# A gated cross-attention and FFN layer on one core: the third FFN weight is transposed behind the last projection and split by GpSimd, and the product stage works by PSUM banks

**Profile.** How to read it: one execution, slowest core, us unless ns; L and a number is a source line. 1 busy time by engine, 2 the same in 40 slices (tenths; PEclk the granted TensorE clock), 3 DMA queues, 4 the chain that set the end, 5 groups by cost and what they waited for, 6 DMA issues and landing times.

```text
span 439.1 us, 6840 instructions
## 1 busy us (share of the span) xinstructions
PE 428.5 (98%) x2432; PEld 296.8 (68%) x2432; DVE 335.9 (76%) x641; ACT 291.3 (66%) x380; POOL 115.2 (26%) x123
## 2 busy tenths in 40 slices
PE   6899999999999999999999999999999999999997
PEld 5888888999988898444444444444444444888886
DVE  6686669667574686864446799999888889997784
ACT  4687468577647353853334899995687778977750
POOL 1158444475759551000000213342000000000000
PEclk9999999999999999999999999999999999999999
DMA  7960002000200200200000000000000001334442
GB/s 233 321 199 1 0 2 96 2 1 2 96 1 0 97 1 6 91 0 0 0 0 1 0 0 1 0 0 1 0 0 0 0 0 40 109 126 138 143 143 73
DMA packets 20673, 21.14 MB, mean 48 GB/s; under 512 B 825, under 2 KB 20392, under 8 KB 20648
## 3 DMA queue, kind: packets, MB, share of 16 engines
q1 hardware_dynamic: 20628, 20.82, 15.1%
q10 hardware_dynamic: 20, 0.00, 0.0%
HBM read 12.43 MB, written 8.39 MB: 47 GB/s over the span
## 4 chain that ended last, share of the span: by engine, by line
PE 62%; issue 17%; DVE 13%; ACT 6%; POOL 0%; POOLq 0%; DVEq 0%; ACTq 0%
PE ps L795 13%; PE ps L760 9%; PE ps L568 5%; PE ps L765 5%; PE ps L580 5%; PE ps L586 5%; PE ps L582 5%; DVE cols L1501 5%; PE ps L549 4%; DVE hid L1517 2%; ACT hid L1058 2%; PE ps L535 2%; PE ps L558 1%; PE ps L625 1%; PE ps L617 1%
## 5 line engine op out<-in xcount | busy, mean ns | idle before, releaser
L760 PE MATMUL ps<-xh,wuh 128*128 128x512 f16 x192 | 72.8, 379 | 0.9 <-DVE gq L1540 0.9
L760 PE MATMUL ps<-xh,wul 128*128 128x512 f16 x192 | 72.8, 379 | 0.0
L765 PE MATMUL ps<-xl,wuh 128*128 128x512 f16 x192 | 57.1, 379 | 0.0
L1480 DVE TENSOR_REDUCE cols<-hid x10 | 22.9, 2286 | 24.5 <-ACT hid L1035 24.5
L795 PE MATMUL ps<-wdh,oh 128*128 128x256 f16 x168 | 37.4, 273 | 0.0
L795 PE MATMUL ps<-wdl,oh 128*128 128x256 f16 x168 | 37.4, 273 | 0.0
L1035 ACT ACTIVATE hid<-ps 128x2048 f32 x10 | 18.7, 1875 | 27.7 <-PE ps L765 27.7
L486 POOL PARTITION_ALL_REDUCE cols<-cols x4 | 1.5, 366 | 134.5 <-DVE cols L1438 128.6
L760 PE MATMUL ps<-xh,wgh 128*128 128x512 f16 x96 | 36.4, 379 | 0.0
L760 PE MATMUL ps<-xh,wgl 128*128 128x512 f16 x96 | 36.4, 379 | 0.0
L760 PEld LDWEIGHTS ps<-xh,wuh 128*128 (+1 forms) x192 | 18.8, 98 | 24.2 <-issue 1.9
(11 more groups left out here) (235 smaller groups left out, 1024.5 us busy)
## 6 DMA issues: line engine op xcount, KB each, us to landing
x_scratch<-xa SPq DMA_DIRECT2D x4, 1024.0 KB, 4.4
xo<-x_scratch SPq DMA_DIRECT2D x16, 256.0 KB, 2.8
out_dram<-xo SPq DMA_DIRECT2D x15, 256.0 KB, 2.4
xa<-in_x SPq DMA_DIRECT2D x3, 1024.0 KB, 12.9
xa<-in_x SPq DMA_DIRECT2D x4, 256.0 KB, 4.1
wv<-in_L_xattn_W_qv SPq DMA_DIRECT2D x1, 1024.0 KB, 8.6
wr<-in_L_ffn_w_gate SPq DMA_DIRECT2D x1, 768.0 KB, 10.2
wr<-in_L_ffn_w_up SPq DMA_DIRECT2D x1, 768.0 KB, 11.5
```

The source lines that it names most:

```text
L760: pe.matmul(ps[hf][:, q, :], w_[:, d, ds(k * P, P)], xh[:, d, n], start=d == 0 and w_ is wh, stop=False)
L765: mm = pe.matmul(ps[hf][:, q, :], wh[:, d, ds(k * P, P)], xl[:, d, n], start=False, stop=d == KD - 1)
L1480: dve.tensor_reduce(gmx[:, ds(k * 2 + hf, 1)], unit(hid, k, hf), AX.X, ALU.max, apply_absolute_value=True).then_inc(gm_done, 1)
```

**Timings so far.**

| | us |
|---|---|
| median of three runs | 439.55 (439.47 to 439.56) |
| the profiled execution: its time | 440.99 |
| its span in the trace | 439.1 |
| PE busy | 428.5 (98%) |
| DVE busy | 335.9 (76%) |
| ACT busy | 291.3 (66%) |
| POOL busy | 115.2 (26%) |

**Task.**

```python
def act_qdq(x):
    scale = jnp.maximum(jnp.max(jnp.abs(x)) / qmax, 1e-12)      # qmax = 32767
    return jnp.clip(jnp.round(x / scale), -qmax - 1.0, qmax) * scale

def ffn(x, w_gate, w_up, w_down):                               # 256 -> 768 -> 256
    x = act_qdq(x)
    up = act_qdq(x @ lpbq_dequant(w_up).T)
    gate = act_qdq(x @ lpbq_dequant(w_gate).T)
    sig = fixed_qdq_u16(jax.nn.sigmoid(gate))
    gate = act_qdq(gate * sig)
    o = act_qdq(gate * up)
    return o @ lpbq_dequant(w_down).T

x = x + tanh(g_xattn[0]) * xattn(layernorm(x), ctx, w_sim, b_sim, W_qv, b_qv)
x = x + tanh(g_ffn[0]) * ffn(layernorm(x), w_gate, w_up, w_down)
```

**Patch.**

- The three transposes of the third weight (w_down) move out of the tile pipeline's iteration 21 to just behind the last projection, where six of seven filling matmuls (keep_warm) go. ACT copies each transposed part, whole, to a new float32 buffer wdt, and GpSimd makes the high and the low half from it in the gate stage. DVE no longer takes part. wdt uses the bytes of h, which the hidden values of unit 10 take later.
- Behind the matmul for the maximum of y stand 8 filling matmuls instead of 10. PE waits for 6 weight parts before the gate stage and for the rest before the down stage.
- In the product stage PE signals every bank of every unit. From unit 2 on ACT takes the absolute value bank by bank (four instructions in place of one), and DVE multiplies the sign in two halves of 1024, the first once two banks are ready.

```diff
+    h_home = list(a)
     h = place(a, "h", [P, 2, TB, D], F32)
+    wdt = place(h_home, "wdt", [P, 3, 2 * D], F32)
...
-        TURN_AT = {19: (0, 1, 2), 20: (3, 4, 5), 21: (6, 7, 8)}
+        TURN_AT = {19: (0, 1, 2), 20: (3, 4, 5)}
...
+            pool.wait_ge(xq_rdy, NC)
+            pool.wait_ge(wth_rdy, 9)
+            for q in range(3):
+                w_ = pool.tensor_copy(w_part(2, q, 0), wdt[:, q])
+            w_.then_inc(wn_rdy, 1)
+            pool.wait_ge(wn_rdy, 4)
+            for q in range(3):
+                w_ = pool.tensor_tensor(w_part(2, q, 1), wdt[:, q], w_part(2, q, 0), ALU.subtract)
+            w_.then_inc(wt_rdy, 1)
             over_all(1)
...
             pe.wait_ge(x1_rdy, L)
-            keep_warm(7)
+            for i in range(6, 9):
+                turn_w(i)
+            keep_warm(1)
             turn_y_last(0)
             keep_warm(2)
             turn_y_last(1)
...
-            keep_warm(10)
+            keep_warm(8)
+            pe.wait_ge(wth_rdy, 9)
...
-                        hidden_unit(k, hf, wh, wl, done, first)
+                        hidden_unit(k, hf, wh, wl, done, first, bank0_ps)
...
-            pe.wait_ge(wt_rdy, 9)
+            pe.wait_ge(wt_rdy, 6)
...
-            hidden(wuh, wul, 2 * KF, False, ubank_ps, ubank0_ps)
+            hidden(wuh, wul, 2 * KF, False, ubank_ps, ubank_ps)
...
             pe.wait_ge(half_free[0], 3 * KF + 1)
+            pe.wait_ge(wt_rdy, 7)
...
+            def turned_down(q):
+
+                act.wait_ge(wt_ps, 7 + q)
+                act.activation(wdt[:, q], w_banks[q], ACT.Copy).then_inc(wth_rdy, 1)
+
             def turned_y_last():
                 norm_y_last(0)
+                turned_down(0)
                 norm_y_last(1)
                 for t in range(2):
+                    if t == 1:
+                        turned_down(1)
                     act.wait_ge(l_yT_ps, t + 1)
...
                 y_.then_inc(yT_rdy, 1)
+                turned_down(2)
...
             def up_int(k, hf):
-                act.wait_ge(unit_ps, 2 * NU + k * 2 + hf + 1)
-                plain(act)
-                act.activation(au[:, hf, :], ps_half(hf), ACT.Abs, scale=c_cu).then_inc(au_rdy, 1)
+
+                for q in range(4):
+                    if q < 3:
+                        act.wait_ge(ubank_ps, k * 6 + 3 * hf + q + 1)
+                    else:
+                        act.wait_ge(unit_ps, 2 * NU + k * 2 + hf + 1)
+                    if not isinstance(k, int):
+                        plain(act)
+                    a_ = act.activation(au[:, hf, bank_of(q)], ps[hf][:, q, :], ACT.Abs, scale=c_cu)
+                    if q % 2:
+                        a_.then_inc(aubank_rdy if q == 1 else au_rdy, 1)
...
-            weight_part(8)
             dve.wait_ge(ym_ps, 1)
...
             def product_sign(u):
 
                 k, hf = u // 2, u % 2
+                if u < 2:
...
+                for part in range(2):
+                    at = hf * HALF + part * HALF // 2
+                    g_ = gq[:, k, at:at + HALF // 2]
+                    dve.wait_ge(aubank_rdy if part == 0 else au_rdy, u - 1 if part == 0 else u + 1)
+                    i_ = dve.tensor_tensor(g_.bitcast(BF16), g_, ps[hf][:, 2 * part:2 * part + 2, :].rearrange("p a n -> p (a n)"),
+                                           ALU.mult)
+                i_.then_inc(half_free[hf], 1)
```

More of the change, by code:

```diff
@@ L256, in build @@
         half_free = [sem("half0_free"), sem("half1_free")]
-        gbank_ps, ubank0_ps, ubank_ps, aubank_rdy = map(sem, ("gbank_ps", "ubank0_ps", "ubank_ps", "aubank_rdy"))
+        gbank_ps, ubank_ps, aubank_rdy = map(sem, ("gbank_ps", "ubank_ps", "aubank_rdy"))
         gqv_rdy, gqa_rdy, gqp_rdy, sqv_rdy, sqp_rdy = map(sem, ("gqv_rdy", "gqa_rdy", "gqp_rdy", "sqv_rdy", "sqp_rdy"))
@@ L1036, in _ @@
             act.preload_act_table(ACT.Sigmoid)
+            act.wait_ge(wt_rdy, 7)
             act.wait_ge(gm_done, NU - 1)
@@ L1097, in _ @@
                     up_int(k, hf)
[L1098 to L1107, removed]
+            for hf in range(2):
+                product_int(KF - 1, hf)
+                up_int(KF - 1, hf)
             def gate_sign(c):
@@ L1430, in _ @@
                 for i in TURN_AT.get(m, ()):
-                    if i < 8:
-                        weight_part(i)
+                    weight_part(i)
             last_y()
@@ L1537, in product_sign @@
                 k, hf = u // 2, u % 2
-                g_ = gq[:, k, hf * HALF:(hf + 1) * HALF]
-                dve.wait_ge(au_rdy, u + 1)
-                dve.tensor_tensor(g_.bitcast(BF16), g_, ps_half(hf), ALU.mult).then_inc(half_free[hf], 1)
+                if u < 2:
+                    g_ = gq[:, k, hf * HALF:(hf + 1) * HALF]
+                    dve.wait_ge(au_rdy, u + 1)
+                    dve.tensor_tensor(g_.bitcast(BF16), g_, ps_half(hf), ALU.mult).then_inc(half_free[hf], 1)
+                    return
+                for part in range(2):
[5 more added lines that the diff above has]
+                i_.then_inc(half_free[hf], 1)
             def product_max(u):
@@ L1552, in last_product_max @@
                 dve.wait_ge(pq_rdy, NU)
-                dve.wait_ge(aubank_rdy if part == 0 else au_rdy, 2 if part == 0 else NU)
-                if part == 1:
-                    dve.wait_ge(aubank_rdy, 3)
+                dve.wait_ge(aubank_rdy if part == 0 else au_rdy, NU - 2 if part == 0 else NU)
                 dve.tensor_tensor_reduce(half_of(hid, NU - 1)[:, n], pq[1][:, n], au[:, 1, n], 1.0, 0.0,
```

**Outcome.** Change in run time: -0.28%.

| | before | after |
|---|---|---|
| median of 12 runs each, us | 439.45 (438.58 to 441.07) | 438.17 (436.99 to 439.98) |
| ratio | | 0.9972, 95% interval 0.9962 to 0.9983 |
| the profiled execution: its time | 440.99 | 438.24 |
| its span | 439.1 | 436.3 |
| PE busy | 428.5 | 424.8 |

The kernel became faster by 0.28%, that is 1.23 us of 439.45, with an interval from 0.75 to 1.67 us; the two medians in the table differ by 1.28 us. The median after, 438.17 us, stands 0.03 us under the lower end of the forecast's range, 438.2; the forecast had started from 439.55 us, the median of three runs, and the ratio applied to that gives 438.3 us. Times in the traces are us from the start of the span.

A forecast was written before the change was run, and what follows sets the result against it. It took a chain of waits through DVE, POOL and ACT to bound the attention's end, and PE the gate and down stages; 0.25 + 0.4 = 0.65 us less gave 438.9 us, range 438.2 to 439.5.

The forecast's parts named there:

- within 0.2%: Whole kernel: the outcome that its time changes by no more than 0.2% either way; chance 0.60.
- faster by more: Whole kernel: the outcome that it becomes faster by over 0.2%; chance 0.33.
- The 12 transposes that leave PE at the end of the attention are worth nothing: End of attention: 1.47 us of transposes stand behind the matmuls releasing tile 14's residual, so the chain does not shorten; counted nothing.
- The rival that would have had the chain shorten with PE: End of attention: the last tile's chain does shorten with PE's, time near 437.8 us; no chance of its own given.
- Two fills fewer are worth 0.25 us and not the 0.43 us that they last: Gate stage start: 0.43 us earlier by the fills, but DVE has xl only at 180.39, leaving about 0.25 us.
- The product stage keeps its pace by banks, and gains at its end alone: Product stage: PE keeps its pace; DVE's last maximum, ending at 370.64, could end about 1 us sooner.
- the feared way to a slower kernel: Product stage: ACT, with four waits and instructions per unit, falls behind PE; 1.5 us gives 440.5 us; slower in all: 0.07.
- The gain at the start of the down stage is capped by the 24 fills: Before the down stage: PE runs 24 fills and waited only 0.42 us for DVE, so about 0.4 us is gained.

**Why the prediction was right in the main and short in its size.**

The change made the kernel faster by 1.23 us (0.75 to 1.67) in the timed runs. Two seams cause it, and the traces show 0.24 us at the start of the gate stage and 0.59 us at the start of the down stage, together 0.83 us. The larger part, 0.59 us, comes from the product stage by banks, the smaller from two filling matmuls fewer (0.18 us) and from the transposes that moved behind the last projection (0.06 us). With a race between GpSimd and VectorE in the up stage held to the same order in both kernels, by one more wait on GpSimd, the medians of 12 runs each differ by 0.78 us. The forecast was 0.65 us and a time of 438.9 us, and held "within 0.2%" for likelier than "faster by more"; it came out faster by 0.28%.

- **The 12 transposes that leave PE at the end of the attention are worth nothing: nearly right.** They took 1.47 us of an engine that looked full. But the chain ran from the residual of the last but one tile through VectorE, GpSimd and ScalarE to the last residual, and without the transposes it became only 0.06 us shorter: that last residual waited for PE's last projection before (it starts 6.93 us behind the first), and no longer does (6.87 us). With the third weight's new way alone, the stretch from the first of these residuals to the gate stage went from 12.68 to 12.61 us. PE spent most of the time waiting 1.07 us for ScalarE. The rival that would have had the chain shorten with PE, for a time near 437.8 us, did not come; the transposes' full 1.47 us would have given 437.4 us.
- **Two fills fewer are worth 0.25 us and not the 0.43 us that they last, as the low half of x is ready only then: right that this start is capped by when x is ready, but the size was too large, and that the seam's total agrees is luck.** The stretch to the gate stage shrank by 0.24 us, but with the cut of the fills alone it was 0.18 us. The 0.06 us from the transposes, counted as nothing, made up the rest. The forecast let PE take the low half the moment that VectorE has it; PE takes it 0.10 us later when it comes just in time (ready at 178.28, taken at 178.38 in the kernel after). The high half allows no more either: in all four traces with 8 fills the first gate matmul starts 0.54 us after VectorE starts to convert x to that half. Which of the two halves ends the gain is not told apart.
- **The product stage keeps its pace by banks, and gains at its end alone: right.** From PE's restart to the first fill it was 51.81 us before and after. ScalarE takes four shorter instructions for each unit and still waits 0.61 us for PE before the fourth; that it might fall behind was the feared way to a slower kernel (1.5 us on the forecast is 440.4 us, and not the 440.5 that it gave), and did not come. ScalarE in the timeline of the kernel after, third and fourth bank of a unit and the next product (start, us, engine, line, what, and idle time before it in brackets):

```profile
348.81 0.69 ACT L1118 ACTIVATE au<-ps,cols 128x512 int16<-128x512 f32 x1 [0.15 <-PE ps L779]
350.11 0.69 ACT L1118 ACTIVATE au<-ps,cols 128x512 int16<-128x512 f32 x1 [0.61 <-PE ps L779]
350.69 1.99 ACT L1107 ACTIVATE pq<-hid,cols 128x2048 int16 x1
```

- **The gain at the start of the down stage is capped by the 24 fills: right, but mis-sized at 0.4 us.** The fills last beyond VectorE's last maximum (370.64 us in the kernel before), until 372.85 us by the trace, and what they cover is the way from that maximum to the first input of the down stage. That input came 0.88 us sooner, where the forecast had about 1 us. The gain was 0.59 us, from 5.77 to 5.18 us between the first fill and the first down matmul, and the bank-wise product stage alone gave just that. The forecast took the printed idle time of 0.42 us. That counts from the end of the last fill's printed duration, which includes its pipeline; the next matmul would have started one spacing (5.18 / 24 = 0.216 us) after the last fill started. The price of a wait between pipelined matmuls is read from start to start. The cap itself was shown by the kernel after with 20 fills: PE then waits for VectorE, and gains 0.29 us more.
- **No further gain was forecast, and no trace shows one: the rest of the measured difference is most likely sampling, which is argued and not shown.** From the last but one tile on, the traces of the two kernels differ by 0.70 us: the 0.83 us less 0.13 us that GpSimd's late start of an all-reduce took back, also in a kernel without its new work. The medians say 1.28 us. A kernel that differs from the kernel after by four fills fewer had a median of 438.43 us over 10 runs, when the kernel before had 439.37 over 31: 0.94 us. Two events move single executions by more than the 0.58 us between 1.28 and 0.70. One is the race in the up stage: in four of six profiles without the fixed order GpSimd started first and VectorE's instruction took 3.94 us in place of 2.29, which costs 0.9 us by the first of the 24 fills. The kernel with nothing but two fills fewer runs the same GpSimd program as the kernel before, and showed the other order. Holding the order gave 0.9980 (0.9969 to 0.9991) on the kernel before, and its 12 runs then lay within 438.10 to 438.62 us. The other is how soon PE speeds up in the first 17 us, told below. Whether the change also makes the good order more frequent stays open: too few executions of one kernel were traced.

What a better forecast needed most was to read the idle time at the down stage right (0.2 us).

**What to carry to other kernels.**

An engine that is 98% busy is still not the path: before work is moved off it, follow the chain of waits through the spot, and see whether it leaves that engine there; here 1.47 us of PE were worth 0.06 us. Fills that keep PE busy ahead of a stage are a fixed lower bound on when the stage starts, so count them from start to start, and cut them when a change lets the data come sooner (here the change earned 0.88 us, and 24 fills passed on 0.59). When a difference is under half a per cent, compare stretches between the same two instructions in several traces, not whole spans.

**What the runs showed of the hardware.**

**VectorE and GpSimd shut each other out.** VectorE's product of ag and sq (both in SBUF, 128 x 2048, int16) takes 2.29 us alone, and 3.94 us when GpSimd's conversion of hid to gq starts 0.2 to 0.5 us ahead of it. GpSimd's instruction takes 1.98 us alone, and 3.94 or 3.98 us when it starts 0.20 or 0.16 us behind. The one that starts first keeps its time, nearly (2.0 to 2.3 us for GpSimd), and the other ends about when both would have run one after the other: as with a lock and not a share. VectorE's reduction of PSUM ran alongside GpSimd's conversion at its usual 2.28 or 2.29 us in the runs with the fixed order. The Trainium skill, page "SBUF — State Buffer", section "Who interferes with whom", says that a VectorE instruction with two SBUF inputs contends with a GpSimd instruction that reads SBUF, and that issue order decides which of them blocks. This case's traces agree, with 3.94 against 2.29 us.

**PE's speed at the start varies from run to run.** The same group of 8 matmuls, the second score of the first batch, before and after:

```profile
12.91 2.42 PE L549 MATMUL ps<-cp,hT 128*128 128x154 f32 x8 [0.69 <-ACT hT L867]
```

```profile
12.18 1.32 PE L560 MATMUL ps<-cp,hT 128*128 128x154 f32 x8 [0.69 <-ACT hT L882]
```

The row of the granted clock says 1.00 in both, but the matmuls take twice as long in the first, as between 1.2 and 2.4 GHz. In all eight profiles such a group runs slowly at 9 us (1.91 to 2.29 us), after PE has worked in short pieces with waits since 2.5 us. They had become fast by the group at about 12 or 13 us in seven of them, and only by that at about 17 us in the profile of the kernel before. DVE's eighth pair of norm statistics then starts at 25.54 us in the kernel before, at 23.49 in the kernel after, and between 23.52 and 24.03 in the six others: 2.05 us between the extremes, before the change has touched anything. From there to the residual of tile 14 it is 141.58 us in the kernels before and after. The Trainium skill, page "TensorE: Matmul & The Clock Gate", section "What's actually happening", says that the same kernel measures a different number of slow matmuls from run to run. These starts agree with that.
